# Cross-attention on one core: scores with the keys over the partitions, four heads' rows as columns, and no transposes of exponentials

**Trace summary.** The page is one execution under the profiler, slowest core; times in us unless marked ns, Lnnn a source line. Parts: engine busy times, 40 slices in busy tenths (PEclk is TensorE's granted clock), DMA queues, the critical chain, the costliest instruction groups (busy, mean ns, idle before and its releaser), DMA issues.

```text
span 641.5 us, 11718 instructions
## 1 busy us (share of the span) xinstructions
PE 626.4 (98%) x3870; PEld 556.2 (87%) x3870; DVE 486.6 (76%) x1059; ACT 439.2 (68%) x1129; POOL 74.2 (12%) x93
## 2 busy tenths in 40 slices
PE   8989998999999999999999999999999999999997
PEld 7778877899889998898888988889888988889886
DVE  4768877778878788777887688777887687876884
ACT  3767776757777677666777577776776677766771
POOL 5230001400022000210004000130002100040000
PEclk9999999999999999999999999999999999999999
DMA  6021255332424224162310312120120311100001
GB/s 193 23 63 28 63 134 120 92 106 64 89 66 107 75 55 113 43 159 44 68 49 17 88 39 40 42 55 31 38 63 16 86 38 38 41 4 11 14 13 43
DMA packets 53053, 39.66 MB, mean 62 GB/s; under 512 B 36294, under 2 KB 50322, under 8 KB 53010
## 3 DMA queue, kind: packets, MB, share of 16 engines
q1 hardware_dynamic: 52722, 38.12, 24.8%
q10 hardware_dynamic: 288, 0.98, 0.4%
HBM read 27.15 MB, written 11.93 MB: 61 GB/s over the span
## 4 chain that ended last, share of the span: by engine, by line
PE 85%; DVE 8%; ACT 3%; issue 2%; DMA 1%; DVEq 0%; ACTq 0%; SPq 0%
PE tbank L679 17%; PE ring L551 9%; PE pv L748 9%; PE pv L749 9%; PE pv L750 9%; PE ring L552 9%; PE ring L553 9%; PE ring L759 4%; DVE mx L902 3%; DVE wt_lo L1032 2%; PE tbank L681 2%; ACT weights L786 1%; ACT wt_hi L872 1%; PE ring L559 1%; PE ring L592 1%
## 5 line engine op out<-in xcount | busy, mean ns | idle before, releaser
L872 ACT ACTIVATE wt_hi<-tbank 128x512 fp32r<-128x512 f32 (+1 forms) x312 | 181.7, 583 | 172.6 <-PE tbank L679 115.8
L902 DVE TENSOR_REDUCE mx<-ring 128x1 f32<-128x512 f32 (+1 forms) x309 | 193.7, 652 | 89.0 <-PE ring L553 88.6
L1032 DVE TENSOR_TENSOR wt_lo<-tbank,wt_hi 128x512 fp32r<-128x512 f32 (+3 forms) x312 | 189.8, 621 | 34.2 <-ACT wt_hi L872 34.0
L786 ACT ACTIVATE weights<-ring,neg_max 128x512 f32<-128x512 f32 (+1 forms) x309 | 200.7, 660 | 0.4
L679 PEld LDWEIGHTS tbank<-ident,weights 128*128 128x128 f32 (+1 forms) x1144 | 136.1, 140 | 53.8 <-issue 16.9
L679 PE MATMUL tbank<-ident,weights 128*128 128x128 f32 (+1 forms) x1144 | 176.8, 271 | 5.8 <-DVE wt_lo L1032 4.6
L551 PE MATMUL ring<-ctxT_hi,q_hi 128*128 128x512 f32 (+2 forms) x309 | 138.1, 447 | 1.6 <-DVE xT_lo L918 1.6
L748 PE MATMUL pv<-wt_hi,ctx_hi 128*128 128x384 f32 (+1 forms) x341 | 125.9, 369 | 0.0
L552 PE MATMUL ring<-ctxT_lo,q_hi 128*128 128x512 f32 (+2 forms) x309 | 117.9, 382 | 0.0
L553 PE MATMUL ring<-ctxT_hi,q_lo 128*128 128x512 f32 (+2 forms) x309 | 117.5, 380 | 0.0
L749 PE MATMUL pv<-wt_hi,ctx_lo 128*128 128x384 f32 (+1 forms) x341 | 116.9, 343 | 0.0
(11 more groups left out here) (126 smaller groups left out, 465.2 us busy)
## 6 DMA issues: line engine op xcount, KB each, us to landing
q_hi<-q_store_hi SPq DMA_DIRECT2D x28, 200.0 KB, 3.9
q_lo<-q_store_lo SPq DMA_DIRECT2D x28, 200.0 KB, 4.2
ctx_in<-in_ctx_dram SPq DMA_DIRECT2D x7, 704.0 KB
recip_rows<-recip_line SPq DMA_DIRECT2D x24, 192.0 KB, 4.3
q_store_hi<-stage SPq DMA_DIRECT2D x16, 200.0 KB, 2.9
q_store_lo<-stage SPq DMA_DIRECT2D x16, 200.0 KB, 3.8
q_store_hi<-stage SPq DMA_DIRECT2D x16, 150.0 KB, 2.6
q_store_lo<-stage SPq DMA_DIRECT2D x16, 150.0 KB, 3.0
```

Of the source, the lines that this page charges most:

```text
L786: done = act.activation(weights[:, t % 2, START[c]:START[c] + WIDTH[c]], src[:, 0:WIDTH[c]], ACT.Exp, bias=neg_max[:, t:t + 1], accum_out= ...
L872: act.activation(wt_hi[g % 2][:, CS * c:CS * c + CS, at:at + r], tbank[k % TBANKS][:, :, 0:r], ACT.Copy).then_inc(wt_hi_done, 1)
L902: dve.tensor_reduce(mx[:, t, c:c + 1], src[:, 0:WIDTH[c]], AX.X, ALU.max).then_inc(chunk_max, 1)
L1032: done = dve.tensor_tensor(wt_lo[g % 2][:, part, at:at + r], tbank[k % TBANKS][:, 0:n, 0:r], wt_hi[g % 2][:, part, at:at + r].bitcast(F32) ...
```

**Timings so far.**

| what | value |
|---|---|
| time, median of 3 (range) | 643.74 us (643.65 to 645.31) |
| the profiled execution: time, span | 643.25 us, 641.5 us |
| TensorE busy | 626.4 us (98%) |
| VectorE busy | 486.6 us (76%) |
| ScalarE busy | 439.2 us (68%) |
| GpSimd busy | 74.2 us (12%) |
| granted TensorE clock, mean | 0.999 |

**Task.**

```python
qh = (q @ W_qs).reshape(B, Lq, N_HEAD, K_DIM)            # q: (8, 100, 128)
kh = (k @ W_ks).reshape(B, k.shape[1], N_HEAD, K_DIM)    # k = v = ctx: (8, 1444, 128)
vh = (v @ W_vs).reshape(B, v.shape[1], N_HEAD, V_DIM)
attn = jnp.einsum('bqhd,bkhd->bhqk', qh, kh) / temperature
attn = jax.nn.softmax(attn, axis=-1)
out = jnp.einsum('bhqk,bkhd->bqhd', attn, vh).reshape(B, Lq, N_HEAD * V_DIM)
x = out @ fc_w + fc_b + residual
return layernorm(x) * ln_g + ln_b
```

**Patch.** Scores are now computed transposed. A slot of 128 keys lies over the partitions, and the 400 rows of four heads are the columns; a batch has 4 groups of four heads, a group 6 pairs of slots, and a step of the program handles one pair (24 steps a batch, 192 in all). The keys are padded to 12 full slots by repeats, and slot 0 holds the remaining 36 keys stacked three times.

Maxima of a row now run across partitions: VectorE takes the maximum of pairs elementwise, TensorE transposes the 128 x 400 maxima, VectorE reduces them to 100 x 4, and TensorE spreads them over all partitions into a PSUM bank. ScalarE copies scores to SBUF, VectorE subtracts the spread maxima there, and ScalarE takes the exponential in place, then a copy as high part for the first four pairs; GpSimd computes the low part. The last two pairs (four slots) go into the product in plain float32. Sums over keys are made by GpSimd (pairs added up), VectorE (one reduction of six slots) and TensorE (against a column of ones); reciprocals are spread by TensorE, not through DRAM. The high parts of the context move from GpSimd to ScalarE. The pairs lag behind their scores: shift and exponential by 7 steps, low part by 9, product by 10. The loop over batches is unrolled.

```diff
+SPLIT = 4
+STEPS = NG * PAIRS
+SHIFT, EXP, LOW_HALF, PRODUCT = 7, 8, 9, 10
+MAX_STEP, SPREAD_STEP, SUM_STEP, ATTEND_STEP = 0, 1, 3, 4
...
-            def scores(dst, parity, t, c):
-                pe.matmul(o, q_hi[:, lhs], ctxT_hi[:, parity, keys], start=True, stop=False)
-                pe.matmul(o, q_hi[:, lhs], ctxT_lo[:, parity, keys], start=False, stop=False)
-                pe.matmul(o, q_lo[:, lhs], ctxT_hi[:, parity, keys], start=False, stop=True).then_inc(scores_ready, 1)
+            def scores(b, t):
+                g, p = pair_of(t)
+                for i in range(2):
+                    s = 2 * p + i
+                    o = s_bank[t % 2][:, i, 0:QB]
+                    pe.matmul(o, ctxT_hi[:, b % 2, keys], q_hi[:, rows], start=True, stop=False)
+                    pe.matmul(o, ctxT_hi[:, b % 2, keys], q_lo[:, rows], start=False, stop=False)
+                    done = pe.matmul(o, ctxT_lo[:, b % 2, keys], q_hi[:, rows], start=False, stop=True)
+                done.then_inc(scores_ready, 1)
...
-                def transpose_weights(t, c):
...
+            def product(u):
+                for s in range(2 * p, 2 * p + 2):
+                    if s == 0:
+                        pe.matmul(o, ctx_rest[0:STACK, :], wt_hi[0:STACK, 0, :], start=True, stop=False)
+                    elif p < SPLIT:
+                        pe.matmul(o, ctx_hi[:, s, :], wt_hi[:, s, :], start=False, stop=False)
+                        pe.matmul(o, ctx_hi[:, s, :], wt_lo[:, s, :], start=False, stop=False)
+                        done = pe.matmul(o, ctx_lo[:, s, :], wt_hi[:, s, :], start=False, stop=False)
+                    else:
+                        done = pe.matmul(o, ctx_whole[:, s - 2 * SPLIT, :], weights[:, g % 2, s, :],
+                                         start=False, stop=(s == SLOTS - 1))
...
+                def transpose_maxima(t):
+                    pe.wait_ge(mx_ready, b * NG + t // PAIRS)
+                    for h in range(QG):
+                        done = pe.transpose(dst[0:Q, P * h:P * h + P], mx_all[:, Q * h:Q * h + Q], ident[:, :])
...
+                def spread(dst, src):
+                    for h in range(QG):
+                        done = pe.transpose(dst[:, Q * h:Q * h + Q], src[:, h:h + 1].broadcast_to([Q, P]), ident[0:Q, 0:Q])
...
+                def sum_up(t):
+                    pe.wait_ge(whole_summed, b * NG + (g + 1))
+                    for h in range(QG):
+                        done = pe.matmul(bank(e, kind)[0:Q, QB + h:QB + h + 1], total[:, Q * h:Q * h + Q], one[:, 0, :],
+                                         start=True, stop=True)
...
+            def low_half(b, u):
+                done = pool.tensor_tensor(wt_lo[:, part, :], weights[:, g % 2, part, :], wt_hi[:, part, :].bitcast(F32),
+                                          ALU.subtract)
...
+            def add_up(b, u):
+                    pool.tensor_tensor(mine[:, slots(p), :], mine[:, slots(p), :], mine[:, slots(p - 1), :], ALU.add)\
+                        .then_inc(sum_steps, 1)
...
-                done = act.activation(weights[:, t % 2, START[c]:START[c] + WIDTH[c]], src[:, 0:WIDTH[c]], ACT.Exp,
-                                      bias=neg_max[:, t:t + 1], accum_out=row_sum[:, t, c:c + 1])
+            def exponentials(b, t):
+                act.activation(pair_weights(u), pair_weights(u), ACT.Exp).then_inc(exp_done, 1)
...
+                act.activation(wt_hi[:, slots(p), :], pair_weights(u), ACT.Copy).then_inc(wt_hi_done, 1)
...
+                act.activation(pair_weights(t), s_bank[t % 2][:, :, 0:QB], ACT.Copy).then_inc(scores_copied, 1)
...
-                dve.tensor_reduce(mx[:, t, c:c + 1], src[:, 0:WIDTH[c]], AX.X, ALU.max).then_inc(chunk_max, 1)
+            def pair_maximum(b, t):
+                dve.tensor_tensor(mx[:, :, :], s_bank[t % 2][:, :, 0:QB], other, ALU.max).then_inc(pair_max, 1)
+                if p == PAIRS - 1:
+                    dve.tensor_tensor(mx_all[:, :], mx[:, 0, :], mx[:, 1, :], ALU.max).then_inc(mx_ready, 1)
+            def row_maximum(b, t, src):
+                dve.tensor_reduce(row_max[:, :], src[0:Q, :].rearrange("q (h k) -> q h k", h=QG), AX.X, ALU.max)\
+                   .then_inc(row_max_ready, 1)
+            def shift(b, t):
+                spread = max_bank[:, 0:QB].rearrange("p (a r) -> p a r", a=1).broadcast_to([P, 2, QB])
+                dve.tensor_tensor(pair_weights(u), pair_weights(u), spread, ALU.subtract).then_inc(shifted, 1)
+            def total_up(b, t):
+                dve.tensor_reduce(total[:, :], weights[:, g % 2, 2 * SPLIT - 2:SLOTS, :].rearrange("p s r -> p r s"),
+                                  AX.X, ALU.add).then_inc(whole_summed, 1)
```

More of the change, by code:

```diff
@@ L54 @@
 BEFORE = {1: [0], 2: [1], 3: [2], LOOP: [3, LOOP], LAST: [LOOP]}
[L55 to L61, removed]
+NEXT_CTX = {14: [("ctxT", 0)], 16: [("ctxT", 1)], 18: [("ctxT", 2)]}
+SIDES = [{t: list(NEXT_CTX.get(t, [])) for t in range(STEPS)} for kind in range(LAST)] + [{}]
+for t, some in enumerate(([("wqT", 1), ("wkT", 1)], [("q", 1), ("A", 4)], [("A", 5)], [("q", 2), ("X", 0)],
+                          [("q", 3), ("wvT", 0)], [("wvT", 1), ("M", 0)], [("M", 1), ("X", 1)], [("M", 2), ("M", 3)])):
+    SIDES[0][t] += some
+Q_STEPS = [(0, t) for t in (8, 9, 10, 11, 12, 13, 15, 17, 19, 20, 21, 22)] + [(1, t) for t in (0, 1, 2, 3)]
+Q_STEPS += [(1, t) for t in (5, 7, 20, 21, 22)] + [(2, t) for t in (0, 2, 4, 6, 20, 22)]
+Q_STEPS += [(3, t) for t in (0, 2, 4, 6, 7)]
 for n, (kind, t) in enumerate(Q_STEPS):
     SIDES[kind][t].append(("Q", n))
+assert not any(SIDES[kind].get(STEPS - 1) for kind in range(LAST + 1))
 def cross_attention(nc, x, ctx, w_q, w_k, w_v, fc_w, fc_b, ln_g, ln_b, out):
@@ L77, in cross_attention @@
     LOW = slice(64, 64 + REST)
+    QB = QG * Q
     assert [b for some in SETS for b in some] == list(range(1, B)) and len(Q_STEPS) == len(SETS) * HEADS
-    assert D == P and V == P and Q <= P and TILES == GROUPS[-1].stop
+    assert D == P and V == P and Q <= P and QB <= 512 - QG
     assert 32 < REST and STACK <= P and LOW.stop <= STACK and LOW.start % 32 == 0
[L83 to L116, removed]
     def set_of(n):
@@ L122, in set_rows, with last_step, has_scores, has_pair @@
         return slice(Q * (SETS[i].start - 1), Q * (SETS[i].stop - 1))
+    def last_step(kind):
+        return STEPS + (DRAIN if kind == LAST else 0)
     def sides(kind, t):
         return SIDES[kind].get(t, [])
+    def has_scores(t):
+        return t < STEPS
+    def has_pair(kind, t, lag):
+        return t < STEPS + lag and not (kind == 0 and t < lag)
     def step_entries(kind, t):
-        scores = [("s", t + 1, c) for c in range(CHUNKS)] if (kind, t) != (LAST, TILES - 1) else []
-        return scores + [(what, t, n) for what, n in sides(kind, t)]
@@ L131, in cross_attention @@
[L131 to L139, removed]
+        entries = []
+        if t % PAIRS == MAX_STEP and t <= STEPS and not (kind == 0 and t == MAX_STEP):
+            entries.append(("max", t, 0))
@@ new lines, in step_entries @@
+        if t % PAIRS == SUM_STEP and not (kind == 0 and t < 2 * PAIRS):
+            entries.append(("recip", t, 0))
+        if kind and t == PROJ_STEPS[0]:
+            entries.append(("proj", t, 0))
+        if kind == LAST and t == LAST_PROJ[1]:
+            entries.append(LAST_PROJ)
+        return entries + [(what, t, n) for what, n in sides(kind, t)]
+    LAST_PROJ = ("proj", STEPS + 5, 0)
+    S_BANKS, PV_BANK, MAX_BANK, SIDE_BANKS = [0, 1, 2, 3], 4, 5, [6, 7]
+    early_bank = {("wqT", 0): 7, ("wkT", 0): 6, ("xT", 0): 3, ("A", 0): 5, ("A", 1): 4, ("A", 2): 2, ("A", 3): 1,
+                  ("q", 0): 3, ("ctxT", 0): 0, ("ctxT", 1): 7, ("ctxT", 2): 6}
@@ L179, in cross_attention @@
-    assert all(sum(len(PRODUCT[t]) for t in group) == SLOTS for group in GROUPS)
+    START = ("wqT", "wkT", "wvT", "A", "M", "q", "X", "xT")
+    late = [e for t in range(STEPS) for e in sides(0, t) if e[0] in START]
+    plain = [e for e in early + late if e[0] not in ("q", "ctxT", "X")]
+    in_order = [[] for _ in range(LAST + 1)]
+    in_order[0] += [(e, early_bank[e]) for e in early]
+    for kind in range(LAST + 1):
+        queue = list(SIDE_BANKS) if kind else [5, 4, 7, 6]
+        for t in range(last_step(kind)):
+            if kind == 0 and t == PAIRS:
+                queue = [which for which in queue if which in SIDE_BANKS]
+            for e in step_entries(kind, t):
+                which = queue.pop(0)
+                in_order[kind].append((e, which))
+                if e[0] == "proj":
+                    proj_bank = which
+                else:
+                    queue.append(which)
+            if kind and t == PROJ_STEPS[-1]:
+                queue.append(proj_bank)
@@ L181, in filled @@
+    bank_of = [dict(users) for users in in_order]
     def filled(e):
@@ L288, in cross_attention @@
         result_ready, stored = sem("result_ready"), sem("stored")
+        SUMS = 4
```

(184 more changed lines are left out.)

694 lines of the change are left out of this document (247 added, 447 removed).

**Outcome.** The edit cost 18.6% of the run time.

The kernel after takes 763.29 us (759.83 to 771.08, 4 runs) against 644.52 us before (643.65 to 645.89, 4 runs): a ratio of 1.1857, 95% interval 1.175 to 1.1964. The profiled execution took 766.59 us; its span is 764.9 us.

What follows compares the result with a forecast made beforehand. VectorE was to take over from TensorE as the bound: 32 groups of 18.5 us make 592 us, plus 22 before the first scores and 22 of drain: 636 us, range 603 to 676 (faster 0.5, same 0.08, slower 0.42).

Steps and rivals of the forecast that it cites:

- TensorE's transposes go, and TensorE no longer sets the end alone: On TensorE: about 122 us of transposes of exponentials removed, new work added, its own work down by some 55 us.
- VectorE becomes the bound, at 134 ns plus 1.08 ns a column: On VectorE: 1.0 us per new 800-column operation, 17.2 us of work a group; ScalarE (16 us) and GpSimd (about 14) fit.
- The reduction of 2,400 columns (2.7 us or more, its stride is large): VectorE's reduction in each group, priced at 2.7 us or more within the group's 16 us.
- Waits of 1.3 us a group: VectorE waits about 1.3 us a group in two exchanges with TensorE, for row maxima and reciprocals, making 18.5 us.
- 22 us before the first scores: Start of the kernel: 22 us added to the groups' 592 us.
- the drain: End of the kernel: 22 us through eleven steps, no longer hidden by matmuls.
- The forecast's way to the other side: Strongest counter-case: VectorE's waits in four tightly coupled queues are 2.5 us a group instead of 1.3, giving 675 us.
- Its other half: Alternative in the counter-case: GpSimd at work all the time lengthens VectorE's operations by as much, giving 675 us.

**Why the prediction was wrong: the reduction of the sums was mis-sized, and its price comes back twice.**

The main cause of the measured outcome is VectorE's reduction of the sums over keys. It takes 4.3 us in each of 32 groups, where 2.7 were forecast, and the other engines wait behind it. With it cut to one slot of six (0.56 us, the other sums left out) the kernel took 629.9 us, 2% less than before; with the same 2,400 columns read contiguously, as sums of other elements (2.64 us), 683.4 us; as it is, 763.3 us. So 80 of the 127 us between the forecast of 636 us and the measured time are the price of the reduction's size.

**TensorE's transposes go, and TensorE no longer sets the end alone: right.** The forecast took 122 us of transposes away, added 64 us of new work, and expected some 55 us less. With the reduction cut to one slot TensorE was busy for 583 us against 626 before. In the kernel after it is busy for 641 us, and the lower clock accounts for the difference: a mean of 0.904 over a span of 764.9 us is 73 us short of the full clock (an estimate; with the reduction cut, 0.982 of 630.8 us is 11 short). Its share of the chain of waits fell from 85 to 47%.

**VectorE becomes the bound, at 134 ns plus 1.08 ns a column: right in part.** The time does follow VectorE (below, about 0.8 us for each us of its reduction), but VectorE is busy for only 77% of the span and holds 31% of the chain of waits: it is the middle of four engines that wait for each other. The price held for all but one of its large operations: the new 800-column ones took 979 to 991 ns against 1.0 us forecast. ScalarE (837 ns where it reads scores) and GpSimd (1,947 ns) came out near their slopes too, and hold 2 and 6% of the chain.

**"The reduction of 2,400 columns (2.7 us or more, its stride is large)": the step that failed.** The forecast took VectorE's slope for an operation whose access pattern no row shows; the doubt was written down and not priced. The reduction measured 4.3 us. Between its first and last start, 60.7 and 747.5 us, the kernel after has 31 periods of 22.15 us on the mean, where 18.5 were forecast. Here is the row of the reduction in the kernel after (duration in ns: least, median, most; first and last start in us), and below it the same from the run with the contiguous view.

```profile
L1042 DVE TENSOR_REDUCE total<-weights x32: 4199/4314/4341, 60.7 to 747.5; 128x400 f32<-128x2400 f32 x32
```

```profile
L1042 DVE TENSOR_REDUCE total<-weights x32: 2636/2643/2652, 60.4 to 667.2; 128x400 f32<-128x2400 f32 x32
```

The contiguous view gave the forecast's size and a period of 19.57 us. So the difference of 80 us between these two runs is what the mis-sized term cost, though the reductions themselves differ by only 53 us. The rest comes back through TensorE. In a handover read from the timeline it finishes the scores that it may compute and stands idle for 2.0 us; its granted clock is then about 0.51, the lower of its two levels, for some 3 us, in which the last product of the group takes 3.0 us instead of 1.5, and VectorE waits 2.7 us for that product's copy. With twelve matmuls of zeros put into the wait the clock stayed at 0.988 on the mean, the last product at the same place took 1.6 us, and the kernel took 725.8 us: about 38 us are the price of the clock. Three runs with less loss of clock (means of 0.982, 0.954 and 0.988) lie near a line: 629.9 us at 0.56 us a group, 683.4 at 2.64, 725.8 at 4.37, that is about 0.8 us of time for each us of VectorE's reduction. The kernel after, at 4.3 and a clock of 0.904, lies some 38 us above it.

**Waits of 1.3 us a group: too small, the second term that failed.** With the contiguous reduction, which has the forecast's size, VectorE was busy for 522.5 of the 630 us from 30 to 660, which is 16.2 us of each period of 19.57, and 3.3 us are waits. The forecast had 17.2 and 1.3. So the waits were 2.0 us longer, and luck hid half of it: VectorE's work came out 1.0 us shorter. The forecast added up whole durations, and successive operations overlap a little (in that run the durations add up to 581.5 us, and the busy time is 545.7 us). Even with the reduction sized as forecast the period was 1.07 us longer, 33 us over 31 periods. In the kernel after VectorE was busy for 560.8 of the 710 us from 30 to 740, which is 17.5 us of each period of 22.15, and 4.65 us are waits. The waits are for the scores and, after the reciprocals, for the spread and ScalarE's copy of the product.

**The sum.** Forecast were 22 us before the first scores, 592 for the groups and 22 for the drain. Here are the rows of a score matmul, first in the kernel after and then with the contiguous view; the last two times are its first and last start.

```profile
L548 PE MATMUL s_bank<-q_hi,ctxT_hi x384: 338/346/682, 12.1 to 721.8; 128*128 128x400 f32 x192
```

```profile
L548 PE MATMUL s_bank<-q_hi,ctxT_hi x384: 338/346/683, 11.9 to 643.5; 128*128 128x400 f32 x192
```

In a span of 764.9 us the kernel after has 12 us before the first scores, 710 for the groups and 43 behind the start of the last ones; with the contiguous reduction, in 683.1 us, it is 12, 632 and 40. So the groups took 118 us more than forecast, of which 78 go with the reduction's size and 40 stay. The drain was 21 us longer than forecast and the start 10 us shorter; the two errors cancel in part.

The forecast's way to the other side named the waits (2.5 us a group, 675 us); with the contiguous reduction they were 3.3 us and the kernel took 683.4 us. Its other half, that a busy GpSimd lengthens VectorE's operations, is true of a few: the last maximum of 400 columns took 1,087 ns on the mean and 574 at the least, 0.5 us a group or 16 us of VectorE's time in all; what that adds to the kernel's time isn't shown.

**Not the cause: the place of TensorE's wait.** With TensorE taking up the sums one step later and the reduction where it was, TensorE's wait for the sums fell from 90.8 to 21.2 us, and the kernel took 767.0 us, as long as without this. TensorE then waited 60.2 us for ScalarE's copy of a product, which stood behind a copy of scores, which stood behind a pair maximum, which stood behind the reduction. With scores in two buffers and four queues in program order, VectorE is in the middle of these paths, and TensorE didn't run ahead for 4.3 us.

**Open.** With the reduction in three pieces of two slots, placed in two or three steps, the kernel took 689.4 and 681.3 us; but pieces of two strided slots cost 1.0 us each, 3.0 in all, so that shortened the work as well as the block, and it isn't shown which of the two did it. By the line above, 3.0 us read in one piece would give about 692 us (an estimate), which leaves 3 and 11 us for the placing.

**What to carry to other kernels.**

An operation with an access pattern that no row shows has no price yet: its doubt belongs in the sum, not in a bracket, above all when it stands alone on the engine that becomes the bound. When work moves from one bound engine to four coupled ones, look for the longest single operation on the engine in the middle, and compare it with how far the others can run ahead in their buffers; moving the wait that the profile named did nothing here, because the engine behind it was held just as long. An idle matrix engine can be charged twice: compare the same matmul's duration before and after the wait (here 1.5 and 3.0 us).

**What the runs showed of the hardware that was not expected.**

**A reduction's stride cost depends on more than the stride.** Six slots 400 columns apart: 4,314 ns for 2,400 columns. The same count contiguous: 2,643 ns. Two slots 400 columns apart: 1,004 ns for 800, which is 134 ns plus 1.09 ns a column, the price of VectorE's operations that read without a stride. Which other property decides (six strided columns to a sum instead of two, or the span that they cover) no run here shows. The Trainium skill, "SBUF — State Buffer", says in the section "Door 1: The DMA port swizzle" that each access which crosses to a new 16-byte line pays a penalty; by that both strided views would pay. The six-slot one does (1.7 us more than the contiguous one), the two-slot one doesn't, and the measurement decides.

**VectorE operations with both inputs in SBUF are lengthened while GpSimd works; the reduction isn't.** First the operation `z` in the kernel before, least, median and most of its durations in ns:

```profile
L958 DVE SCALAR_TENSOR_TENSOR z<-y,neg_mean,rows_in x8: 350/352/353, 139.8 to 638.1; 100x128 f32<-100x128 f32 x5, 100x128 f32 x3
```

The same two kinds of rows of the kernel after, for `z` and for the last maximum, and two lines of its timeline:

```profile
L970 DVE SCALAR_TENSOR_TENSOR z<-y,neg_mean,rows_in x8: 352/896/1382, 149.5 to 761.4; 100x128 f32<-100x128 f32 x8
...
L1018 DVE TENSOR_TENSOR mx_all<-mx x32: 574/1002/1794, 28.1 to 723.6; 128x400 f32<-128x400 f32 x32
```

```profile
417.99 1.93 POOL L498 TENSOR_TENSOR weights<-weights 128x800 f32<-128x800 f32 x1
...
419.16 0.90 DVE L970 SCALAR_TENSOR_TENSOR z<-y,neg_mean,rows_in 100x128 f32<-100x128 f32 x1
```

This `z` starts while a GpSimd operation runs and ends just after it (420.06 against 419.92 us); before the change all eight took 350 to 353 ns. VectorE's operations with one input in PSUM keep their 979 to 991 ns, and the reduction, with one input in SBUF, took 4,199 to 4,341 ns all through the run. The Trainium skill, "SBUF — State Buffer", section "Who interferes with whom", says that a VectorE instruction with two SBUF inputs contends with a GpSimd instruction that reads SBUF and that a reduction never does on trn2; this case's trace agrees with both.
